# A fused feed-forward and routing stage: the running count moved to GpSimd, and the order of its work changed on three engines

## What was changed

Four things change in the fused stage. The running count leaves VectorE: GpSimd adds `chosen` to `before` after the fourth scatter, ahead of the last norm product; the factor 512 that the count had now sits in the matrix `ones`, and the one other user of `ones` divides it out. On GpSimd the first norm product is put ahead of the scatters, and the second and third move ahead by one scatter. On TensorE the gate products of the last chunk come ahead of the turns of the quantised rows, the up products stay behind them. On VectorE `front_quant` moves behind the ranks' product and the second maximum, the last chunk's gating behind that, and the two operations of `places` go behind the wait for GpSimd's power, inside the chain of scalars; `place_of` goes ahead of the update of x.

```diff
-            nc.gpsimd.memset(S["ones"][:], 1.0)
+            nc.gpsimd.memset(S["ones"][:], float(E * JT))
...
-            nc.scalar.activation(time[:], ps_t[:], ACT.Tanh, scale=0.5).then_inc(ttanh, 1)
+            nc.scalar.activation(time[:], ps_t[:], ACT.Tanh, scale=0.5 / (E * JT)).then_inc(ttanh, 1)
...
+        tallied = sem("r_tallied")
...
                     pe.wait_ge(rchain, r * LINKS - 2)
+                    pe.wait_ge(tallied, r)
...
                 if on.mid:
                     pe.wait_ge(qT_done, done(i + 1))
                     for n in range(NCH - 1):
-                        chunk(n)
+                        gate_up(n)
+                    gate_of(NCH - 1)
...
                 if on.route_front:
                     turn_mixed(i - FRONT_LAG, par)
                 if on.mid:
-                    chunk(NCH - 1)
+                    up_of(NCH - 1)
...
+            pe.wait_ge(tallied, TILES)
             nc.tensor.matmul(ps_c, S["ones"][:], before[:, 0, :], start=True, stop=True).then_inc(counted, 1)
...
+            def count(r, rpar):
+                pool.wait_ge(ranked, done(r))
+                pool.wait_ge(routed, done(r + 1))
+                if r == 0:
+                    pool.wait_ge(cleared, 1)
+                else:
+                    pool.wait_ge(tallied, r)
+                nc.gpsimd.tensor_tensor(before[:, 1 - rpar, :], col(chosen, r), before[:, rpar, :], ALU.add).then_inc(tallied, 1)
...
+                hidden(0)
                 if on.scatter:
                     name_tokens()
                     scatter(0)
                     scatter(1)
-                hidden(0)
+                hidden(1)
                 if on.scatter:
                     scatter(2)
-                hidden(1)
+                hidden(2)
                 if on.scatter:
                     scatter(3)
-                hidden(2)
+                if on.route_back:
+                    count(i - BACK_LAG, 1 - par)
                 hidden(3)
...
-                def count():
-                    dve.wait_ge(ranked, done(r))
-                    dve.wait_ge(routed, done(r + 1))
-                    if r == 0:
-                        dve.wait_ge(cleared, 1)
-                    v.scalar_tensor_tensor(out=before[:, 1 - rpar, :], in0=col(chosen, r), scalar=float(RANK),
-                                           in1=before[:, rpar, :], op0=ALU.mult, op1=ALU.add)
...
                 if on.mid:
                     chunk(2)
-                if on.route_back:
-                    count()
-                if on.front:
-                    front_quant(i + 1, 1 - par)
                 if on.mid:
                     chunk_max(0)
-                    chunk(3)
                 if on.route_back:
                     hot_ranks()
                 if on.mid:
                     chunk_max(1)
+                if on.front:
+                    front_quant(i + 1, 1 - par)
+                if on.mid:
+                    chunk(3)
                 if on.route_back:
                     ranks()
                 if on.mid:
                     chunk_max(2)
-                if on.route_back:
-                    places()
...
                     dve.wait_ge(r_done, done(i + 1))
+                    if on.route_back:
+                        places()
                     link(base, 4, nc.vector.tensor_scalar(bs[:, par, 4:5], bs[:, par, 1:2], bs[:, par, 3:4], EPS, ALU.mult, ALU.max))
...
+                if on.route_back and not on.mid:
+                    places()
+                if on.route_back:
+                    place_of()
                 if on.back:
                     dve.wait_ge(down_done, done(j + 1))
                     nc.vector.scalar_tensor_tensor(out=col(S["x"], j), in0=ps_y[:], scalar=bs[:, 1 - par, 7:8],
                                                    in1=col(S["x"], j), op0=ALU.mult, op1=ALU.add).then_inc(x_done, 1)
-                if on.route_back:
-                    place_of()
```

More of the change, by code:

```diff
@@ L782, in step, with gate_up, gate_of @@
             def step(i, par, ii, on):
-                def chunk(n):
+                def gate_up(n):
+                    gate_of(n)
+                    up_of(n)
+                def gate_of(n):
                     g = i * NCH + n
@@ L789, in chunk, with up_of @@
                     last.then_inc(gate_done, 1)
+                def up_of(n):
+                    g = i * NCH + n
                     pe.wait_ge(h_done, done(g - 1))
```

## The computation

```python
def activation_quant(x):                      # one scale per token
    s = 127 / clip(max(abs(x), axis=-1), EPS, None)
    return clip(round(x * s), -128, 127) / s

# layer 0: x [4, 512, 512], inner width 2048
q = cond_0(x)                                 # sigmoid(x) * ratio, then quantised
h = silu(bit_linear(q, w_gate)) * bit_linear(q, w_up)
h = ln_weight * h * rsqrt(mean(h * h) + 1e-6)
x = x + bit_linear(h, w_down)                 # h is quantised too

# layer 1: routing, then the experts
m = cond_1(x)
logits = m @ gate_w.T
sel = top_k(sigmoid(logits), 4)
w = softmax(logits)[sel] ; w = w / w.sum()
x = x + sum over the chosen experts of w * expert(m) + 0.05 * small experts
```

## Where the time went without the edit

| quantity | value |
|---|---|
| median of 3 runs | 1075.08 us (1069.38 to 1079.47) |
| the profiled execution: its time, its span | 1076.7 us, 1075.0 us |
| busy over the span: TensorE, VectorE, ScalarE, GpSimd | 86%, 71%, 64%, 59% |
| update of x by the tile (L1170), first and last start | 273.0 and 487.3 us, 16 of them |
| quantisation of the 2048 wide rows (L1124), two starts that follow each other | 362.75 and 377.18 us |
| GpSimd waiting for a place (L973 for VectorE L1108), 290 to 480 us | 28.8 us in 12 waits, 2.4 us at most |
| TensorE waiting for the quantised rows (L817 for VectorE L1124), same stretch | 13.8 us in 14 waits |

### Profiler output for the unedited kernel

One profiled execution on the slowest core, in us unless ns is written; L12 is line 12 of the kernel. 1 busy time (PEld: TensorE's weight loads), 2 busy tenths in 40 slices (PEclk: granted clock), 3 DMA queues, 4 the chain that ended last, 5 costly groups with the idle time before them and its releaser, 6 DMA issues.

```text
span 1075.0 us, 27163 instructions
## 1 busy us (share of the span) xinstructions
PE 920.7 (86%) x6016; PEld 770.8 (72%) x6017; DVE 766.5 (71%) x1597; ACT 684.4 (64%) x1196; POOL 629.7 (59%) x660
## 2 busy tenths in 40 slices
PE   4998688847899999973399999999899998899994
PEld 4998687833455555542389989898899987898883
DVE  6999699936999999985463664737467567556761
ACT  3988688976888888861554554736356456455741
POOL 3689799853467787774435545554455444455343
PEclk9999899978999999986699999999999999999998
DMA  6445443113101011111995695767768869878543
GB/s 198 158 162 175 140 138 121 59 47 131 40 30 41 30 41 41 40 40 38 285 285 97 139 246 120 191 146 170 198 136 217 207 147 256 204 159 212 122 80 49
DMA packets 107492, 143.51 MB, mean 133 GB/s; under 512 B 14848, under 2 KB 64896, under 8 KB 107296
## 3 DMA queue, kind: packets, MB, share of 16 engines
q1 hardware_dynamic: 87248, 98.88, 29.4%
q0 software_dynamic: 20176, 43.84, 20.8%
HBM read 112.22 MB, written 30.46 MB: 133 GB/s over the span
## 4 chain that ended last, share of the span: by engine, by line
PE 23%; DMA 12%; issue 6%; POOLq 2%; DVEq 2%; POOL 2%; DVE 1%; SPq 1%; ACTq 1%; ACT 1%
DMA out<-s_x,e_target 7%; DMA s_x<-rows,e_index 3%; PE ps_e_gate L1488 2%; PE ps_e_gate L1489 2%; PE ps_e_gate L1490 2%; PE ps_e_up L1488 2%; PE ps_e_up L1489 2%; PE ps_e_up L1490 2%; PE ps_rows_T L1479 2%; POOLq L1312 2%; DMA e_stage_gate_up<-in_L_ffn_Wu 2%; PE ps_e_out L1490 2%; PE ps_e_out L1489 2%; PE ps_e_out L1488 2%; PE ps_hidden_T L1515 1%
## 5 line engine op out<-in xcount | busy, mean ns | idle before, releaser
L1440 POOL DMA_INDIRECT out<-s_x,e_target x80 | 131.5, 1644 | 178.5 <-issue 113.1
L1424 POOL DMA_INDIRECT s_x<-rows,e_index x81 | 92.6, 1144 | 74.9 <-POOL e_index L1421 70.9
L1488 PE MATMUL ps_e_gate<-e_gate_up_high,e_rows_T_high 128*128 x320 | 115.5, 361 | 0.0
L1587 ACT ACTIVATE s_x<-ps_e_out 128x512 f32<-128x512 f32 (+1 forms) x80 | 47.3, 592 | 95.2 <-PE ps_e_out L1493 91.4
L973 POOL DMA_INDIRECT lists<-token_of,place x64 | 78.2, 1222 | 49.9 <-DVE place L1108 34.3
L960 POOL TENSOR_TENSOR hidden_ln<-hidden,s_ln 128x512 f32<-128x512 f32 x64 | 83.6, 1316 | 39.0 <-DVE hidden L1040 23.2
L1489 PE MATMUL ps_e_gate<-e_gate_up_low,e_rows_T_high 128*128 x320 | 101.3, 317 | 0.0
L1488 PE MATMUL ps_e_up<-e_gate_up_high,e_rows_T_high 128*128 x320 | 99.5, 311 | 1.9 <-DVE e_gate_up_low L1606 1.7
L1490 PE MATMUL ps_e_gate<-e_gate_up_high,e_rows_T_low 128*128 x320 | 101.0, 316 | 0.0
L1490 PE MATMUL ps_e_up<-e_gate_up_high,e_rows_T_low 128*128 x320 | 98.8, 309 | 0.0
L1489 PE MATMUL ps_e_up<-e_gate_up_low,e_rows_T_high 128*128 x320 | 98.8, 309 | 0.0
(11 more groups left out here) (217 smaller groups left out, 3108.7 us busy)
## 6 DMA issues: line engine op xcount, KB each, us to landing
e_stage_gate_up<-in_L_ffn_Wg SPq DMA_DIRECT2D x32, 384.0 KB, 5.8
e_stage_gate_up<-in_L_ffn_Wu SPq DMA_DIRECT2D x32, 384.0 KB, 6.7
s_x<-in_gate_T SPq DMA_DIRECT2D x16, 512.0 KB, 5.2
s_x<-in_up_T SPq DMA_DIRECT2D x16, 512.0 KB, 5.3
s_x<-in_down_T SPq DMA_DIRECT2D x16, 512.0 KB, 4.8
e_stage_down<-in_L_ffn_Wd SPq DMA_DIRECT2D x32, 256.0 KB, 4.0
e_stage_down<-in_L_ffn_Wd SPq DMA_DIRECT2D x64, 128.0 KB, 5.1
key<-in_side_T SPq DMA_DIRECT2D x16, 256.0 KB, 5.5
```

Source lines behind the costliest of these rows:

```text
L1424: nc.gpsimd.indirect_dma_start(x[:, n, :], None, S["rows"], bass.IndirectOffsetOnAxis(idx[:, n:n + 1], 0), bounds_check=TOKENS + P - 1).th ...
L1440: nc.gpsimd.indirect_dma_start(S["out"], bass.IndirectOffsetOnAxis(to[:, n:n + 1], 0), y[:, n, :], None, bounds_check=TOKENS + P - 1, oob_ ...
L1488: nc.tensor.matmul(out, lhs_hi[:, at], rhs_hi(k), start=(k == 0), stop=False)
```

## Forecast, written ahead of the run

VectorE's full list set the 14.43 us step; cut to 13.5, it yields to loops of 14.4 to 14.9 us. 0 to 6 us more over 12 steps, less about one early, likeliest plus 3: 1078 us, range 1066 to 1088.

## Measured

Run time went up by 3.6%.

| | before | after |
|---|---|---|
| time, median | 1076.48 us (4 runs) | 1114.78 us (4 runs) |
| ratio, 95% interval | | 1.0358 (1.0315 to 1.0401) |
| span of the profiled execution | 1075.0 us | 1112.8 us |
| granted TensorE clock, mean of the span | 0.953 | 0.938 |
| full step of the fused stage | 14.43 us | 16.2 to 19.8 us, mean 18.14 |

The changed kernel is slower by 38 us. One of the four runs after, 1130.3 us, is a slow one and is left out of the ratio. All of the loss lies in the fused stage. The first two fences are the instructions of one line, before and after: the least, median and longest duration in ns, then the first and the last start in us. The last update of x starts 39.6 us later than before; the first gather of the experts starts 38.2 us later, and from there to the last gather it is 523.5 us before and 522.2 us after.

A forecast was written before the change was run, and what follows sets the result against it.

The forecast's parts named there:

- the terms of VectorE's own list: VectorE, full step: about 1.9 us removed (count 1.42, place 0.61 to about 0.15), 0.9 us returned by the 2048 wide quantisation.
- the price of front_quant: VectorE, front's quantisation: begins about 1.2 us later after the first chunk's gating; no longer duration foreseen.
- The loop that it put at 14.4 to 14.9 us: Loop through front_quant, front's turn, logits, scores, last square, sum of squares, power and reciprocal: closes in about 14.4 to 14.9 us.
- GpSimd's chain, put at 14.4 us: GpSimd's own loop in the fused stage: closes in about 14.4 us a step.
- full clock throughout: TensorE in the fused stage: the prediction gave no term for a fall of the granted clock.
- The strongest way to slower: Second norm product also meets the one-hot compare: about 1.1 us more in each of 12 steps, about 1091 us.
- The upper end of the range, 1088 us: Slow end of the predicted kernel time, 1066 to 1088 us; chance 0.25 of slower by over 1%.
- the gain: Fused stage: VectorE's saving mostly lost to other loops, 0 to 0.5 us more for each of 12 full steps.
- the 13.5 of the prediction: VectorE's list in a full step: near 13.5 us; if it alone set the step, about 1064 us.

## Afterwards

### Why the prediction was wrong

**The main cause.** The change put work of GpSimd and VectorE side by side, in two places, where the two hold each other up: the front's quantisation runs into a scatter and a norm product, and a copy that the scatters wait for runs into the 2048 wide quantisation. The fused stage's step went from 14.43 us to 18.14 us, over some eleven steps the 38 us. At full clock the step is 16.4 us: the changed kernel with 24 useless turns put into TensorE's wait, which kept the clock at 1.00, took 16.46 us a step and 1097.35 us, and two steps of the changed kernel itself that ran at 1.00 took 16.2 and 16.4 us. The other 1.7 us a step, 17 us in all, are TensorE at half clock behind a wait of 2.0 us. Either moved order is enough by itself for a loss of 2%: with front_quant put back alone, so that GpSimd's order remains, the kernel took 1101.3 us at 16.29 us a step; with the norm products put back alone 1098.92 us; and the kernel before with only the new place of front_quant (and of the last chunk's gating behind it) 1097.95 us, with most steps at 15.85 us. The two do not add: in the changed kernel at full clock the chain behind front_quant and GpSimd's list end within 0.2 us of each other. Only together did they bring the low clock into most steps. With both put back the kernel took 1082.66 us, 0.5% over the kernel before.

**Right: the terms of VectorE's own list.** The prediction had 1.9 us a step leaving VectorE by the count and the place, and 0.9 us coming back because the 2048 wide quantisation is held by the first norm product. The count left, at 0.26 us on GpSimd; the place's first operation took 0.16 us, from 0.61; the quantisation took 1.9 to 2.1 us, from 1.21. The Trainium skill, GPSIMD Engine Reference, section 1 (Specifications), lists GpSimd's SBUF interfaces as "Shared with VectorE (contention with DVE instructions in a 2-port perf mode or with two SBUF inputs)". The trace agrees: the count and the place, with two SBUF inputs, lost 1.2 and 0.5 us beside a norm product, while a maximum of 512 columns beside one stayed at 0.67 us.

**Wrong: the price of front_quant.** The prediction had the front's quantisation of 512 columns, front_quant, begin 1.2 us later after the first chunk's gating and had no term for a longer duration. The start was right (9.15 us behind that gating, from 7.94), the duration was not: it starts 0.47 us into a scatter and waits through the scatter and the norm product behind it, 2.14 us in the median of 16 for 0.41. The prediction had treated the same conflict carefully for the quantisation of 2048 columns and did not ask it again for the one of 512, which is the same operation. TensorE's turn of the front waits for it, 20 us in ten waits between 290 and 480 us. The loop that it put at 14.4 to 14.9 us took 16.4 at full clock.

**Wrong: GpSimd's chain, put at 14.4 us.** With front_quant put back it is 16.3 us. The prediction had no term for the copy of one column that names the tokens. This copy had been in GpSimd's idle time, ahead of the wait for the place; behind the first norm product it is held until the quantisation ends (1.18 us for 0.18), and the scatter follows 0.9 us behind it. Moving this copy alone ahead of the product, with front_quant put back, took the step from 16.29 to 14.96 us and the kernel from 1101.3 to 1085.5 us. So the product ahead of the scatters was a small loss, and the copy behind the product the large one.

**Wrong: full clock throughout.** The prediction had no term for it. In the kernel before, TensorE's waits in a full step were 0.64 and 0.26 us, and the granted clock was 1.00. After, TensorE stands for 2.0 to 2.2 us ahead of the front's turn in each of eleven steps; behind that the granted clock of a step falls to 0.82 to 0.91 in nine of them, which is a part of the step at 1.2 GHz, and eight down products take 3.60 us where eight ahead of the wait took 1.89. Such a wait did not always bring the clock down: two of the eleven steps stayed at 1.00. In the kernel before with only front_quant moved, six steps with a wait of 0.98 us stayed at 1.00, and of three with 2.2 us two ran at 0.90. The Trainium skill, TensorE: Matmul & The Clock Gate, section "HAM oscillation — how this bites in real kernels", describes a kernel that waits for data in each tile and starts each tile at the low clock; the trace agrees in nine of the eleven steps, and the useless turns show that it is worth about 17 us here.

**The strongest way to slower, as named, was another one.** It was the second norm product meeting the one-hot compare, about 13 us. In the full steps of the changed kernel the compare took 0.28 us, as before. It is no remote danger, though: in the kernel before with only front_quant moved, the compare met the first norm product and took 1.62 us in each of the last six full steps, and 1.34 us of the 1.42 us by which these steps grew stand there. So what the place of front_quant costs in that kernel, and in the changed one with the norm products put back, is not all front_quant's own; the shares were not separated. The upper end of the range, 1088 us, left no room for waits that stretch into the clock.

**And the gain was not there to be had.** With both orders put back, VectorE's busy time in a step was 13.91 us (14.15 before), and the step still took 15.0 us. Of the 1.9 us taken from VectorE 1.4 came back at another operation: the gate of the mixed rows now ran into a scatter and the norm product behind it, and took 2.08 us for 0.68. With the tokens named ahead of the first norm product and front_quant put back, the gate took 0.68 us and VectorE's list was 13.52 us, the 13.5 of the prediction; the step was 14.96 us even so. So a VectorE list of 13.5 us does not by itself give a step of that length. Which chain sets these 15.0 us was not separated by a run: with both orders put back GpSimd's last product waited 0.77 us for VectorE, and VectorE 0.38 us for ScalarE.

### What to carry to other kernels

Before an operation moves between VectorE and GpSimd or along their lists, write down for each of the two what the other one runs at that moment in the new order, for the small operations too: a copy of one column took 1.18 us for 0.18 once it stood behind a long instruction of the other engine. An operation that only just misses such a meeting in the old order (0.21 us, for the one-hot compare) can be held in the new one without having been moved itself. Follow the chain of each engine through the new order, not only that of the busiest one, since an engine at 75% can set the step once its idle time lies in the wrong place. And where a move makes TensorE wait some 2 us in each step, look for the price in the clock of the matmuls behind the wait, step by step; a few useless turns in the wait show how much it is.

### What the runs showed of the hardware

- The hold goes both ways: a norm product of 1.27 us stretched front_quant from 0.41 to 2.14 us with the scatter ahead of it, and the 2048 wide quantisation stretched a copy of one column on GpSimd from 0.18 to 1.18 us.
- An instruction of VectorE that already waited did not get its turn between two of GpSimd that followed each other: front_quant began at 379.45 us, the scatter ended at 380.00, the product began at 380.03 and ended at 381.30, and front_quant ended at 381.59.
- Two nearly equal starts came out far apart: in the kernel before, a one-hot compare that began 0.21 us ahead of a norm product took 0.28 us; with only front_quant moved, one that began 0.19 us ahead of it took 1.62 us. What decides between the two is not shown.
- 24 turns of 128 columns in a wait, work that changes no result, made this kernel 1.6% faster (1114.78 to 1097.35 us) by keeping the granted clock at 1.00.
